# Attention outputs stored unnormalised, with the inverse denominators multiplied in before the output projection

## The edit

`normalise` (reciprocal of the denominators and a multiply, both on VectorE, in each of 64 steps) goes. ScalarE copies both halves of psO to SBUF instead; the outputs are stored unnormalised, and one row of denominators per head goes to a scratch in DRAM. Once per pair the denominators are loaded as 128x128, inverted by VectorE and stored. In the third stage each batch's outputs are loaded together with the inverses, which a load broadcasts over a head's 32 partitions, and VectorE multiplies the two (128x2048) before the outputs are split in halves. Two buffers of the third stage move by 2 KB in SBUF.

```diff
@@ -337,7 +337,7 @@
 def attend_stage(nc, sem, at, ctx, wq, id_sb, idx_sb, ones, nmax, nmax_parts, before, ahead, xT, lora_A, b_scratch,
-                 bb_scratch, oT):
+                 bb_scratch, oT, den_scratch, rden_scratch):
     KK = 2
@@ -355,8 +355,8 @@
     nmax_rows = at("nmax_rows", [16, 2, P], F32, R2 + 53248)
-    o_sb = at("o_sb", [P, 2, T], F32, R2 + 54272)
-    rden = at("rden", [P, T], F32, R2 + 56320)
+    o_sb = [at("o_sb0", [P, 2, T], F32, R1 + 4096), at("o_sb1", [P, 2, T], F32, R2 + 54272)]
+    den_sb, rden_sb = at("den_sb", [P, P], F32, R2 + 56320), at("rden_sb", [P, P], F32, R2 + 56832)
@@ -378,10 +378,12 @@
     st_done, exp_done = sem("st_done"), sem("exp_done")
-    sum_done, pv_done, rden_done, o_copied = sem("sum_done"), sem("pv_done"), sem("rden_done"), sem("o_copied")
+    sum_done, pv_done, o_copied = sem("sum_done"), sem("pv_done"), sem("o_copied")
+    den_landed, rden_done, rden_stored = sem("den_landed"), sem("rden_done"), sem("rden_stored")
     o_stored = [sem(f"o_stored{i}") for i in range(2)]
...
     st.exp_done, st.pv_done, st.o_copied, st.o_stored = exp_done, pv_done, o_copied, o_stored
+    st.rden_stored = rden_stored
@@ -393,6 +395,25 @@
         return unit(p, u) % 2
+
+    def pair_rows(scratch, p):
+
+        return scratch[2 * p:2 * p + 2].rearrange("b h g t -> (b h g t)").rearrange("(p i) -> p i", i=P)
+
+    def load_den(sp, p):
+        for i in range(2):
+            sp.wait_ge(o_stored[i], 32 * G * (p + 1))
+        sp.dma_start(den_sb[:], pair_rows(den_scratch, p)).then_inc(den_landed, 16)
+
+    def invert(dve, p):
+        dve.wait_ge(den_landed, 16 * (p + 1))
+        if p:
+            dve.wait_ge(rden_stored, 16 * p)
+        dve.reciprocal(rden_sb[:], den_sb[:]).then_inc(rden_done, 1)
+
+    def store_rden(sp, p):
+        sp.wait_ge(rden_done, p + 1)
+        sp.dma_start(pair_rows(rden_scratch, p), rden_sb[:]).then_inc(rden_stored, 16)
@@ -476,7 +497,13 @@
                 sp.wait_ge(o_copied, n - 2)
-                sp.dma_start(oT[2 * po + co, :, go], o_sb[:, (n - 3) % 2]).then_inc(o_stored[(n - 3) % 2], 16)
+                o, b = o_sb[(n - 3) % 2], 2 * po + co
+                sp.dma_start(oT[b, :, go], o[:, 0]).then_inc(o_stored[(n - 3) % 2], 16)
+                sp.dma_start(den_scratch[b, :, go], o[0:P:HD, 1]).then_inc(o_stored[(n - 3) % 2], 16)
+            if p and n < N and s == 5:
+                load_den(sp, p - 1)
+            if p and n < N and s == 7:
+                store_rden(sp, p - 1)
             if more:
@@ -572,6 +599,13 @@
+        def copy_o(n):
+
+            act.wait_ge(pv_done, n + 1)
+            if n >= 2:
+                act.wait_ge(o_stored[n % 2], 32 * (n // 2))
+            nc.scalar.activation(o_sb[n % 2][:], psO[:], ACT.Copy).then_inc(o_copied, 1)
+
         def step(n):
@@ -584,6 +618,8 @@
                 exp(n - 2, 1)
+            if n >= 3:
+                copy_o(n - 3)
             if more and s == 11:
@@ -650,14 +686,6 @@
-        def normalise(n):
-            dve.wait_ge(pv_done, n + 1)
-            dve.reciprocal(rden[:], psO[:, 1]).then_inc(rden_done, 1)
-            if n >= 2:
-                dve.wait_ge(o_stored[n % 2], 16 * (n // 2))
-            dve.wait_ge(rden_done, n + 1)
-            dve.tensor_tensor(o_sb[:, n % 2], psO[:, 0], rden[:], ALU.mult).then_inc(o_copied, 1)
-
         def step(n):
@@ -675,8 +703,8 @@
                 split_maxima(n)
-            if n >= 3:
-                normalise(n - 3)
+            if p and n < N and s == 6:
+                invert(dve, p - 1)
             if more and s == 8:
@@ -844,10 +872,11 @@
     st.sync, st.gpsimd, st.scalar, st.vector, st.tensor = sync, gpsimd, scalar, vector, tensor
+    st.load_den, st.invert, st.store_rden = load_den, invert, store_rden
     return st
...
-def finish_stage(nc, sem, at, ctx, wq, id_sb, idx_sb, before, ahead, xT, oT, Wo, cond2, RA, ffn_B, outT):
+def finish_stage(nc, sem, at, ctx, wq, id_sb, idx_sb, before, ahead, xT, oT, rden_scratch, Wo, cond2, RA, ffn_B, outT):
     RAW, SPLIT = 4, 2
@@ -868,7 +897,7 @@
     x_sb = at("x_sb", [P, 2, KT, T], F32, R0 + 8192)
-    cond_raw, cond_lo = at("cond_raw", [P, RAW, D], F32, R1 + 4096), at("cond_lo", [P, RAW, D], F32R, R1 + 4096)
+    cond_raw, cond_lo = at("cond_raw", [P, RAW, D], F32, R1 + 6144), at("cond_lo", [P, RAW, D], F32R, R1 + 6144)
     cond_hi = at("cond_hi", [P, SPLIT, D], F32R, R0 + 24576)
@@ -891,7 +920,7 @@
     o_landed, x_landed = ([sem(f"{v}_landed_{c}") for c in range(2)] for v in "ox")
-    o_hi_done, o_lo_done = sem("o_hi_done"), sem("o_lo_done")
+    o_normal, o_hi_done, o_lo_done = sem("o_normal"), sem("o_hi_done"), sem("o_lo_done")
     wo_done, x2_done = sem("wo_done"), sem("x2_done")
@@ -913,9 +942,17 @@
+    def rden_land(c):
+
+        return o_raw[:, c, 0]
+
     def load_o(sp, n):
...
             sp.wait_ge(wo_done, KT * (n - 1))
+        sp.wait_ge(before.rden_stored, 16 * (n // 2 + 1))
+        for h in range(HG):
+            sp.dma_start(rden_land(n % 2)[HD * h:HD * h + HD], rden_scratch[n, h:h + 1].to_broadcast([HD, G, T])
+                         ).then_inc(o_landed[n % 2], 16)
         sp.dma_start(o_land(n % 2), oT[n]).then_inc(o_landed[n % 2], 16)
@@ -929,7 +966,7 @@
             for i in range(2):
-                sp.wait_ge(before.o_stored[i], 16 * G)
+                sp.wait_ge(before.o_stored[i], 32 * G)
             load_o(sp, 0)
@@ -949,11 +986,12 @@
             sp.dma_start(fb_raw[ER * half:ER * (half + 1)], ffn_B).then_inc(fb_landed, 16)
-        for s in before.o_stored:
-            sp.wait_ge(s, 16 * N // 2)
+        before.load_den(sp, PAIRS - 1)
         for n in range(B):
...
                 load_o(sp, n + 1)
+            if n == 0:
+                before.store_rden(sp, PAIRS - 1)
             if n:
@@ -974,8 +1012,13 @@
+    def normalise(dve, n):
+        c = n % 2
+        dve.wait_ge(o_landed[c], 16 * (HG + 1) * (n // 2 + 1))
+        dve.tensor_tensor(o_land(c), o_land(c), rden_land(c), ALU.mult).then_inc(o_normal, 1)
+
     def scale_hi(act, n):
-        act.wait_ge(o_landed[n % 2], 16 * (n // 2 + 1))
+        act.wait_ge(o_normal, n + 1)
         nc.scalar.activation(o_part(n % 2, 0), o_land(n % 2), ACT.Copy).then_inc(o_hi_done, 1)
@@ -1049,6 +1092,8 @@
         s = n - LAST
+        if part == 1 and s == 10:
+            normalise(dve, 0)
         if part == 1 and s == 12:
@@ -1203,8 +1248,12 @@
                         add_y(n, 2 * (m - 2) + 1)
+                if m == 3 and n + 1 < B:
+                    normalise(dve, n + 1)
                 if m == 6 and n + 1 < B:
                     scale_lo(dve, n + 1)
+                if m == 6 and n == 0:
+                    before.invert(dve, PAIRS - 1)
                 if m == 6 and n == 0:
...
```

More of the change, by code:

```diff
@@ L1308, in build @@
     oT = nc.dram_tensor("o_scratch", (B, P, G, T), F32).ap()
+    den_scratch = nc.dram_tensor("den_scratch", (B, HG, G, T), F32).ap()
+    rden_scratch = nc.dram_tensor("rden_scratch", (B, HG, G, T), F32).ap()
     b_scratch = nc.dram_tensor("b_scratch", (2, P, NQKV), F32).ap()
@@ L1329, in build @@
             attend = attend_stage(nc, sem, at, ctx, wq, id_sb, idx_a, ones, nmax, nmax_parts, fold, ahead, a["xT"],
-                                  a["lora_A"], b_scratch, bb_scratch, oT)
+                                  a["lora_A"], b_scratch, bb_scratch, oT, den_scratch, rden_scratch)
         with ExitStack() as ctx:
-            finish = finish_stage(nc, sem, at, ctx, wq, id_sb, idx_c, attend, ahead, a["xT"], oT, a["Wo"], a["cond2"],
+            finish = finish_stage(nc, sem, at, ctx, wq, id_sb, idx_c, attend, ahead, a["xT"], oT, rden_scratch, a["Wo"], a["cond2"],
                                   a["RA"], a["ffn_B"], outT)
```

## The program it belongs to

```python
x = x + attn(cond(x, itok_A)) @ w_o         # B=8, T=256, D=1024, all float32
x = x + ffn(cond2(x, itok_C))
# cond:  x @ W.T + b + 2.0 * (x @ A[itok_A]) @ B[itok_A]           (low rank 16)
# attn:  32 query heads of 32, 8 key/value heads, q, k, v = x @ w_q, x @ w_k, x @ w_v
scores = einsum('bhqd,bhkd->bhqk', q, k) / sqrt(32)
weights = softmax(scores, axis=-1)
o = einsum('bhqk,bhkd->bhqd', weights, v).transpose(0, 2, 1, 3).reshape(bs, seq, 1024)
return o @ w_o
# cond2: x @ weight[itok_C].T;  ffn: 4 experts of rank 16, top 2 of a softmax router
```

## Baseline

| | |
|---|---|
| median of 3 runs | 1126.38 us (1125.52 to 1132.72) |
| profiled execution | 1129.62 us, span 1127.9 us |
| TensorE busy | 1040.4 us (92%) |
| VectorE busy | 741.5 us (66%) |
| ScalarE busy | 419.7 us (37%) |
| GpSimd busy | 231.1 us (20%) |
| chain that ended last | PE 74%, DVE 18%, DMA 4%, ACT 2% |
| mean granted TensorE clock | 0.965 |

### Its profile

How to read it: one execution, slowest core, us unless ns; L and a number is a source line. 1 busy time by engine, 2 the same in 40 slices (tenths; PEclk the granted TensorE clock), 3 DMA queues, 4 the chain that set the end, 5 groups by cost and what they waited for, 6 DMA issues and landing times.

```text
span 1127.9 us, 17356 instructions
## 1 busy us (share of the span) xinstructions
PE 1040.4 (92%) x6934; PEld 833.5 (74%) x6934; DVE 741.5 (66%) x1187; ACT 419.7 (37%) x718; POOL 231.1 (20%) x224
## 2 busy tenths in 40 slices
PE   7999997998799988999987999969889999999997
PEld 6877786876568765678665787648569898898896
DVE  6563634588887787776887968885565455455453
ACT  5212132254443444444444534552433232222311
POOL 1000020223222332223321324552311010110100
PEclk9999998999899999899998999989999999999998
DMA  6022121010411113211114113334266456546631
GB/s 245 24 71 71 66 77 28 21 44 26 130 34 35 39 35 99 51 35 34 40 45 110 44 44 109 90 116 167 74 186 216 158 164 213 187 152 203 192 126 38
DMA packets 46687, 108.23 MB, mean 96 GB/s; under 512 B 6402, under 2 KB 23938, under 8 KB 43536
## 3 DMA queue, kind: packets, MB, share of 16 engines
q1 hardware_dynamic: 36880, 72.52, 21.1%
q0 software_dynamic: 9728, 34.61, 9.9%
HBM read 77.73 MB, written 18.36 MB: 85 GB/s over the span
## 4 chain that ended last, share of the span: by engine, by line
PE 74%; DVE 18%; DMA 4%; ACT 2%; issue 1%; SPq 0%; POOL 0%; DVEq 0%; POOLq 0%; ACTq 0%
PE psP L740 16%; PE psW L1004 16%; PE psF L254 10%; PE psG L1032 7%; DVE nmax L642 4%; PE psO L806 4%; DVE q_stack L622 4%; DVE rden L655 4%; PE psP L755 4%; PE psS L782 3%; PE psT L793 3%; PE psX L1241 3%; PE psO L810 2%; PE psY L1260 2%; DVE nmax_parts L648 1%; DMA x_raw<-in_xT 1%
## 5 line engine op out<-in xcount | busy, mean ns | idle before, releaser
L740 PE MATMUL psP<-x_hl,wq 128*128 128x512 f32 x960 | 250.4, 410 | 8.6 <-DVE q_stack L622 8.6
L522 POOL TENSOR_TENSOR p_sum<-probs 128x512 f32<-128x512 f32 x128 | 164.8, 1287 | 453.2 <-ACT probs L572 453.1
L642 DVE TENSOR_REDUCE nmax<-psS 128x2 f32<-128x512 f32 x256 | 164.9, 684 | 119.2 <-PE psS L782 118.3
L740 PEld LDWEIGHTS psP<-x_hl,wq 128*128 128x128 f32 x960 | 183.9, 199 | 44.5 <-ACT u_t L528 5.6
L1004 PE MATMUL psW<-wq 128*128 128x256 f32 x1536 | 198.7, 285 | 12.1 <-DVE wq L983 9.3
L1004 PEld LDWEIGHTS psW<-wq 128*128 128x128 f32 x1536 | 192.0, 192 | 17.4 <-issue 8.2
L572 ACT ACTIVATE probs<-psT 128x512 f32<-128x512 f32 x256 | 138.9, 594 | 122.4 <-PE psT L793 122.1
L1017 DVE TENSOR_TENSOR cond_lo<-cond_raw,cond_hi 128x1024 fp32r<-128x1024 f32 x64 | 78.4, 1235 | 98.5 <-ACT cond_hi L1013 98.4
L1013 ACT ACTIVATE cond_hi<-cond_raw 128x1024 fp32r<-128x1024 f32 x64 | 66.9, 1057 | 156.4 <-PE psG L1032 147.6
L782 PEld LDWEIGHTS psS<-k_stack,q_stack 96*128 96x128 f32 x512 | 79.6, 191 | 46.3 <-DVE nmax L642 30.1
L782 PE MATMUL psS<-k_stack,q_stack 96*128 96x256 f32 x512 | 88.5, 291 | 26.3 <-DVE nmax L642 19.2
(11 more groups left out here) (123 smaller groups left out, 1267.1 us busy)
## 6 DMA issues: line engine op xcount, KB each, us to landing
cond_raw<-in_cond POOLq DMA_DIRECT2D x64, 512.0 KB, 4.2
x_raw<-in_xT SPq DMA_DIRECT2D x32, 256.0 KB, 4.2
q_stack<-q_stack SPq DMA_DIRECT2D x32, 256.0 KB, 3.0
o_scratch<-o_sb SPq DMA_DIRECT2D x64, 128.0 KB, 2.0
o_raw<-o_scratch SPq DMA_DIRECT2D x8, 1024.0 KB, 6.9
x_sb<-in_xT SPq DMA_DIRECT2D x8, 1024.0 KB, 6.6
outT<-x_sb SPq DMA_DIRECT2D x32, 256.0 KB, 2.5
q_raw<-in_Wqkv SPq DMA_DIRECT2D x24, 256.0 KB, 4.4
```

The lines of the kernel that those rows point to most:

```text
L522: pool.tensor_tensor(p_sum[:, heads], probs[:, 0, heads], probs[:, 1, heads], ALU.add).then_inc(sum_done, 1)
L642: dve.tensor_reduce(nmax[:, n % 2, 2 * hp:2 * hp + 2, qt], psS[:, i % 2].rearrange("p (h k) -> p h k", h=2), AX.X, ALU.max, negate=True).t ...
L740: mm = pe.matmul(out, wq[:, i, w, k * P:(k + 1) * P], x[:, k, part], start=(k == 0 and n_ == 0), stop=False)
```

## On the chip

The edit saved 3.0% of the run time.

The kernel after takes 1093.36 us (median of 4 runs, 1090.44 to 1097.9), before 1126.89 us beside it; the ratio is 0.9701 (95% interval 0.966 to 0.9742). The change makes the kernel 3.0% faster. The profiled execution has a span of 1091.4 us, 36.5 us less than before.

The account below looks back on a forecast made before the run. TensorE was taken to set the attention stage's time, with VectorE holding it up. The terms summed as 1126 - 26 (waits) - 10 (clock) + 5 (ScalarE's copies) + 4 (output stage), about 1099 us, range 1078 to 1118.

Parts of the forecast that it names:

- 26 of 35 us of waits for VectorE: Attention stage: TensorE waits 35 us for VectorE (maxima 19.2, normalised output 8.2, q's low halves 7.6); 26 expected to go.
- 5 back for ScalarE's copies: Attention stage: ScalarE's copy of the accumulators precedes the q copies, each starting 0.6 us later; 5 us lost.
- the other waits for VectorE, for loads and splits: Attention stage: TensorE's remaining waits for VectorE, which the change was said to leave alone; no gain counted.
- The clock: Attention stage, pair changes: clock falls to 0.74; shorter idle stretches should give back some 10 us, dips not vanishing.
- eight multiplies and the broadcast loads: Output stage: multiplies of about 2.4 us each delay rows' low halves, a broadcast load joins each output load; 4 us lost.
- The inversions: Four inversions per pair, small and a step late, were said to cost nothing.
- The rival: Output stage: VectorE stalls before each multiply, TensorE waits 4 us or more per batch; attention returns under 15: 1143 us; slower 0.05.

## Looking back

### Why the direction was right and the terms were not

**What made the kernel faster.** The main cause is that VectorE no longer runs a 1.75 us reciprocal and a 0.42 us multiply in the few attention steps in which TensorE waits for VectorE. With this work alone put back, its result thrown away and the accumulators still freed by ScalarE, the kernel took 1126.11 us, ratio to before 0.9963, against 0.9701 for the change. Put back only in the 33 crowded steps it took 1126.01 us; in the other 31 steps, 1094.89 us. So 63 to 65 us of VectorE's busy time are free in one half of the steps and cost all of the loss in the other, although its busy time in the stage is nearly the same (411.0 and 413.6 us). That ScalarE frees the accumulators sooner may have a part in the gain beside this: the kernel with the work put back has waits of its own (5.1 us of VectorE for ScalarE's copy), and no run priced the old, late release. With the copy moved to VectorE, 0.69 us per step, the ratio was 0.978, so 0.8% of the 3.0% hang on who copies.

**Why these steps.** The crowded steps are those in which VectorE evacuates k and q in close succession (4 to 6) and splits the next pair's x (11 and 12). VectorE and TensorE each keep to a fixed order. The timeline of before, at step 11 of the second pair (start us, length us, what; idle in brackets):

```profile
441.49 1.75 DVE L655 RECIPROCAL rden<-psO 128x256 f32<-128x256 f32 x1
...
443.34 0.42 DVE L659 TENSOR_TENSOR o_sb<-psO,rden 128x256 f32<-128x256 f32 x1
...
443.68 2.83 DVE L413 TENSOR_TENSOR x_hl<-x_raw,x_hl 128x512 fp32r<-128x512 f32 x3
443.80 0.34 SPq L479 DMA_DIRECT2D o_scratch<-o_sb  x1
...
443.92 1.07 PE L806 MATMUL psO<-probs,v_sb 128*32 128x256 f32 x16 [0.94 <-DVE o_sb L659]
444.18 2.51 SPq L405 DMA_DIRECT2D x_raw<-in_xT  x5
...
446.43 1.28 DVE L642 TENSOR_REDUCE nmax<-psS 128x2 f32<-128x512 f32 x2
447.17 1.10 PE L782 MATMUL psS<-k_stack,q_stack 96*128 96x256 f32 x4 [1.04 <-DVE nmax L642]
...
447.89 0.63 ACT L409 ACTIVATE x_hl<-x_raw 128x512 fp32r<-128x512 f32 x1 [4.49 <-DMA x_raw<-in_xT]
...
451.10 0.42 PE L721 MATMUL psP<-x_hl,a_stack 128*32 128x256 f32 x1 [1.37 <-DVE x_hl L413]
...
457.13 2.78 DVE L622 TENSOR_TENSOR q_stack<-psP,q_stack 32x512 fp32r<-32x512 f32 x4
...
460.06 4.58 PE L740 MATMUL psP<-x_hl,wq 128*128 128x512 f32 x12 [1.77 <-DVE q_stack L622]
```

The reciprocal holds back the splits of x, these the maxima, these the scores; and a second one, at 454.82, holds back the evacuation of q and so the next projection. The waits of TensorE that this ends in are 0.9 to 1.8 us long. A second way, which no run isolates, leads through SyncE (SPq in the rows), which issues loads and stores: in its order the loads of x (444.18) stand behind the store of the normalised output (443.80), and ScalarE then waits 4.49 us for them. Behind that stands the split that TensorE awaits for 1.37 us at 451.10; the change took these waits for splits (3.9 us in all) away. After, the same stretch reads:

```profile
429.98 2.25 DVE L434 TENSOR_TENSOR x_hl<-x_raw,x_hl 128x512 fp32r<-128x512 f32 x3 [0.18 <-ACT x_hl L430]
...
432.52 1.79 PE L834 MATMUL psO<-probs,v_sb 128*32 128x256 f32 x16 [2.18 <-ACT probs L599]
...
438.58 0.60 ACT L607 ACTIVATE o_sb<-psO 128x512 f32<-128x512 f32 x1
...
442.58 0.59 ACT L555 ACTIVATE u_t<-psP 32x512 f32<-32x512 f32 x1
...
443.26 2.96 PE L768 MATMUL psP<-x_hl,wq 128*128 128x512 f32 x12 [1.57 <-ACT u_t L555]
```

**The idle time was over-sized.** The forecast took 26 of 35 us of waits for VectorE and gave 5 back for ScalarE's copies, net 21 us; TensorE's time without work in the stage fell from 54.6 to 37.1 us, which is 17.5. Of the 35 us 23.4 went, close to the 26. The step that failed is the size of what comes to be waited for next: 15.6 us, not 5. The waits for ScalarE's exponentials rose from 1.4 to 10.5 us, for its copy of u from 0 to 4.5, for GpSimd's sums from 1.4 to 3.4. A second step failed the other way: the forecast said that the change leaves the other waits for VectorE, for loads and splits, alone, and they fell by 8.3 us (splits of x 3.9 to 0, `x_sb` 2.8 to 0, `wq` 8.0 to 6.4). Of the waits for q three became waits for u: at the pair change shown, 1.77 us before and 1.57 after, so the second reciprocal's going won little there. In the stretch above the exponentials that TensorE awaits from 430.3 to 432.5 us stand in ScalarE's order behind the splits of x, which began at 429.31 us after a wait of 0.62 us for the load of x; so here ScalarE was held up by the load and not by the 0.6 us copy of the accumulators. Before u it is otherwise: from 437.63 us to the end of u's copy ScalarE goes from one operation to the next, so the copy at 438.58 stands in full ahead of u, with up to 0.6 of the 1.57 us. Both are read from rows; no run isolates them.

**The clock gave more than forecast, by 4 us at most.** The forecast gave it 10 us; the same 3880 matmuls of the stage took 547.4 us before and 529.4 after, 18.0 us less. Not all of that is the clock. It was at its lower level for 61.4 us of the stage before and for 34.1 after, 27.3 us less, and time at half the clock costs half of itself: at most 13.7 us, an estimate from these figures. Part of the rest lies in groups that a wait breaks up: four score matmuls behind a wait for the maxima took 1.10 us at a granted clock of 1.00 (447.17 above), and 0.63 us without one; there were 15 such waits before and 4 after, which makes about 5 us by estimate. At 453 to 457 us before, behind the waits shown above, the granted clock was 0.50, the 1.2 GHz level (window, length, busy time of PE, PEld, DVE, ACT, POOL, granted clock, DMA share, GB/s):

```profile
449.00:453.00 4.00, 2.26 (x8) 0.87 (x8) 2.89 (x6) 3.22 (x7) 0.00 (x0) 0.70 0.38 134
453.00:457.00 4.00, 3.94 (x20) 3.53 (x20) 3.83 (x7) 2.55 (x5) 1.27 (x1) 0.50 0.14 32
...
461.00:466.00 5.00, 5.00 (x34) 3.14 (x32) 1.97 (x3) 0.91 (x2) 0.00 (x0) 0.68 0.05 12
```

The matmuls of u for the next pair ran there at 0.42 us each, after the change at 0.28, and the twelve projection matmuls took 4.58 us and then 2.96. Between steps 5 and 6 one wait of 1.29 us, for the maxima, was followed by nine projection matmuls in 3.81 us; after the change the same nine took 2.22 us, with no wait. So 3.5 us went there with 1.3 us of idle time. The Trainium skill, page "TensorE: Matmul & The Clock Gate", section "A second HAM failure mode: psum-queue depth-cycling", tells of a bf16 kernel in which brief idle times between groups of matmuls, frequent enough, made the clock swing between its two levels. The trace before agrees in kind, with 61.4 us of the stage at the lower level and the short waits shown above. No run here held the clock alone fixed, so its part is read from the traces and not isolated. It doesn't follow the idle time in proportion either: with VectorE's work put back TensorE's time without work was 59.6 us, more than the 54.6 before, yet the clock was at its lower level for only 41.0 us, and the matmuls took 538.9 us, 9.5 us more than after.

**The output stage cost less than forecast.** The forecast charged 4 us for eight multiplies and the broadcast loads. The multiplies were as long as estimated (2.37 us each, estimate 2.4), but the stage took 318.8 us for 319.5 before. Without loads and multiplies it took 318.0 us, so they cost 0.8 us by one profile of each kernel; the medians, 1091.26 and 1093.36 us in separate comparisons, don't tell that from 4 us. DMA's share rose there from 0.52 to 0.60, and no row shows TensorE waiting for a multiply. The inversions that the forecast puts at four per pair are one per pair, four in all (0.95 us each).

**The rival did not come.** The way to slower needed a stall of VectorE before each multiply; VectorE stood idle 0.0 us before the eight of them.

Sum: forecast -26 - 10 + 5 + 4 = -27 us, measured in the profiles -17.5 - 18.0 - 0.7 - 0.3 (before the attention stage) = -36.5, by the medians -33.5. The forecast 1099 us missed 1093.36 by 6 us because the errors partly cancel: the matmuls shortened by more than forecast and no cost in the output stage, against less idle time won. That the idle time came within 4 us is itself luck in part, as 15.6 us of new waits against 5 forecast met 8.3 us of waits that the forecast had left alone.

### What to carry to other kernels

An operation's total (112 us of reciprocals here) says nothing about its worth: find the steps in which the critical engine waits for its engine, and count it there; in this kernel 31 of 64 were free. If an operation's result isn't needed until a later stage, move it there in the compact form: one row of denominators per head instead of 32 copies makes four reciprocals of 0.95 us out of 64 of 1.75. And price a wait of TensorE with the slow matmuls that follow it: here 17.5 us less idle time came with 18.0 us less time for the same matmuls, at most 13.7 of them by the clock.

### What the hardware showed that was not expected

A reciprocal is long for its size, and wherever it reads from: 128x256 took 1750 ns from PSUM and 1748 ns from SBUF, 128x128 took 946 ns, so 6.3 ns per further column ((1748 - 946) / 128), where the multiply of 128x2048 took 2365 ns, 1.15 ns per column. The Trainium skill, page "VectorE: DVE Perf Modes", section "First, the fixed hardware budget", says that the reciprocal is an iterative division with a repeat count of 8. These rows agree that it takes longer than a simple operation, by 5.4 times the multiply's time per column.

The granted clock fell amid short waits of TensorE, none longer than 1.37 us: after waits of 0.94, 1.04 and 0.34 us, and during the one of 1.37 that ended at 451.10, it went to its lower level. TensorE had been busy for 2.83 of the 4 us from 445 to 449. The clock was still at 0.50 from 453 to 457 us, where TensorE was busy for 3.94 of 4 us.
